# A gated cross-attention and expert layer: how block numbers reach the queues' registers

## The chip, the cores and the metric

The kernel runs on one core of one Trainium2 chip. Its time is the device time of one execution in microseconds (us). Five engines run beside each other, each with a queue of its own: TensorE (PE), VectorE (DVE), ScalarE (ACT), GpSimd (POOL) and SyncE (SP), which here does nothing but issue DMAs. A queue runs its instructions in order, and semaphores order the queues against each other.

## The reference

Rows of 32 sequences of 128 tokens go through a gated cross-attention to a context of 77 tokens, and then through a gated expert layer:

```python
x = x + jnp.tanh(g_xattn[0]) * _L0_xattn_ref(_layernorm(x), ctx_1024, ctx_1024, w_q, w_k, w_v, w_o)
x = x + jnp.tanh(g_ffn[0]) * _L0_ffn_ref(_layernorm(x), sW1, sb1, sW2, sb2, rW1, rb1, rW2, rb2, gW, gb)

# in _L0_ffn_ref: one shared expert (512 wide), and 15 routed ones (256 wide), 3 per token
shared_enc = _expert_stack(x, sW1, sb1, sW2, sb2).sum(0)
weights = jax.nn.softmax(x @ gW + gb, axis=-1)
topv, topi = jax.lax.top_k(weights, TOP_K)
gated = (jax.nn.one_hot(topi, E_ROUTER) * topv[..., None]).sum(axis=-2)
router_out = _expert_stack(x, rW1, rb1, rW2, rb2)     # gelu(x W1 + b1) W2 + b2
return shared_enc + jnp.einsum('ebtd,bte->btd', router_out, gated) + x
```

All data are float32; weights and inputs come from DRAM.

## The kernel before, in words

**Stages.** Attention for 32 sequences runs until about 198 us. The tokens are routed meanwhile: for each of two halves of the tokens (2048 tokens, three experts each) GpSimd scatters every token's row into a DRAM area of its expert (`rows_by_expert`). The expert stage then works off 64 blocks, 32 for each half, of 256 rows each. Last, GpSimd gathers each token's three result rows from DRAM (96 indirect DMAs, 48 for each half, line 683), and VectorE adds them with their gates, beside the shared expert on TensorE.

**Blocks.** Of four blocks in a row (a group, `NX = 4`), three are whole: 256 rows of one expert. The fourth is paired (`paired(u)`): two units of 128 rows, each of an expert of its own. Which rows, which expert and which place in the results a block has is known only at run time. VectorE's `table(h, 3)` computes it once for each half from small matmuls: row codes, result codes and experts of 24 whole blocks and 16 units. The codes of three whole blocks are packed into one word, those of a pair into another (`block_words`), the experts stand one by one (`block_expert`).

**What each queue does for block u.** SP: `load_rows(u)` issues the DMA of the block's rows into one of four buffers (two DMAs of 128 rows for a pair, and two more for the pair's first-layer weights, `pair_w1`, line 454); `store_rows(u - 4)` issues the DMA of a result. The order on SP is fixed by the loop behind line 550: `load_rows(u + 2)`, `store_rows(u - 4)`, and in ten iterations a store of padding rows for the second half (line 421). `load_rows(u + 2)` waits until the buffer's rows were transposed (block u - 2), `store_rows(u - 4)` until VectorE has written the result (`y_ready`). TensorE: transposes the rows of block u + 2 (line 1572), layer 1 of block u + 1 (1590 to 1592, or 1587 for a pair), layer 2 of block u (1612). ACT rounds the transposed rows and does the gelu (859); VectorE computes the rounding's rest (1124), copies whole blocks' layer 1 weights out of the resident ones (1138) and adds the second bias (1150).

**How a queue reads a number.** `value_load` reads one word from SBUF into a register. SP does this six times in a group: a word for three row codes (436), one for a pair's (445), two experts of a pair (453), a word for three result codes (556), one for a pair's (564). The codes are cut out of the words by remainder and division when the address is formed. ACT (852), VectorE (1133) and TensorE (1601) each read the five experts of a group in five loads.

## Time and profile before

| | us |
|---|---|
| median of 3 runs | 452.46 (451.43 to 453.78) |
| the profiled execution | 452.01 |
| its span, first to last instruction | 450.2 |
| busy: PE, DVE, ACT, POOL | 375.8, 281.5, 260.4, 226.8 |

The page divides the span into busy shares of the engines and follows the chain of work that ended last. SP has no busy time in these tables: loads of registers, address steps and issues of DMAs are not counted as busy, and have to be looked up by their lines, where SP's instructions stand as SPq, and those of the other sequencers as DVEq, ACTq, PEldq. A stretch is named by its start and end in us from the first instruction.

### The profile page before, as it was taken

How to read it: one execution, taken by the hardware profiler on the slowest of the kernel's cores; microseconds unless marked ns; L12 is line 12 of the kernel's file. 1: busy time of each engine (PE TensorE's matmuls, PEld its weight loads, DVE VectorE, ACT ScalarE, POOL GpSimd, SP SyncE). 2: the span in 40 equal slices, each digit the busy share in tenths (PEclk: the TensorE clock that was granted, in tenths of full speed). 3: DMA queues.
4: the chain of work that ended last, by engine and by line, in shares of the span. 5: the costliest groups of instructions: out<-in, count | busy, mean ns of one | idle time of the engine just before them, and what ended most of it. 6: DMA issues, size and time to landing. Idle time of an engine off the chain costs nothing.

```text
span 450.2 us, 12569 instructions
## 1 busy us (share of the span) xinstructions
PE 375.8 (83%) x3716; PEld 328.8 (73%) x3716; DVE 281.5 (63%) x961; ACT 260.4 (58%) x592; POOL 226.8 (50%) x245
## 2 busy tenths in 40 slices
PE   3379999999999999999887866696877788999940
PEld 1267878788888888789877866596866777999940
DVE  6256777879788897766554534264754343477962
ACT  4338989889898968776543333253544344664500
POOL 6750120367676665727745410017755454777772
PEclk9859999999999999999998888798999899999985
DMA  4669475767736484345554443345655564233322
GB/s 134 143 176 255 134 206 136 238 177 254 191 115 180 155 269 157 114 148 161 171 153 151 147 127 100 116 130 164 173 160 154 148 167 127 54 99 87 86 75 70
DMA packets 67049, 67.53 MB, mean 150 GB/s; under 512 B 9764, under 2 KB 57636, under 8 KB 66984
## 3 DMA queue, kind: packets, MB, share of 16 engines
q1 hardware_dynamic: 59544, 53.05, 40.4%
q0 software_dynamic: 6352, 13.02, 10.2%
q10 hardware_dynamic: 1088, 0.67, 0.6%
q8 instruction: 32, 0.52, 0.5%
q14 instruction: 33, 0.27, 0.2%
HBM read 38.49 MB, written 27.85 MB: 147 GB/s over the span
## 4 chain that ended last, share of the span: by engine, by line
PE 43%; SPq 12%; DMA 11%; POOL 10%; issue 9%; DVE 9%; ACT 2%; DVEq 1%; ACTq 1%; POOLq 0%
PE psum L1449 8%; POOL k_heads L683 8%; PE psum L1466 6%; DMA w_raw<-rows_by_expert 6%; PE psum L1612 5%; PE psum L1429 3%; PE psum L1587 3%; DVE max_cols L970 3%; PE psum L1572 2%; POOL q_stack L683 2%; PE psum L1396 2%; SPq L454 2%; PE psum L1439 2%; SPq L453 2%; SPq L562 2%
## 5 line engine op out<-in xcount | busy, mean ns | idle before, releaser
L621 POOL DMA_INDIRECT rows_by_expert<-xn_all,row_of x96 | 95.3, 993 | 63.8 <-ACT probs L764 23.6
L859 ACT ACTIVATE probs<-psum,b1c 128x256 f32<-128x256 f32 (+1 forms) x160 | 59.0, 430 | 44.3 <-PE psum L1592 26.5
L683 POOL DMA_INDIRECT k_heads<-outs_by_unit,back_row x60 | 57.4, 956 | 35.5 <-issue 14.6
L1612 PE MATMUL psum<-w_all,probs 128*128 x512 | 73.4, 290 | 1.0 <-DVE probs L1150 1.0
L764 ACT ACTIVATE probs<-psum 77x512 f32<-77x512 f32 x128 | 68.9, 590 | 3.0 <-PE psum L1449 1.7
L1612 PEld LDWEIGHTS psum<-w_all,probs 128*128 128x128 f32 x512 | 68.2, 206 | 1.2 <-issue 1.2
L970 DVE TENSOR_REDUCE max_cols<-psum 128x4 fp32r<-128x312 f32 x128 | 55.2, 472 | 7.3 <-PE psum L1429 6.8
L1150 DVE TENSOR_TENSOR probs<-psum,probs 128x256 f32<-128x256 f32 (+1 forms) x80 | 28.2, 369 | 49.5 <-PE psum L1612 26.4
L1572 PE MATMUL psum<-ident_sb,w_raw 128*128 128x128 f32 x128 | 27.5, 300 | 33.6 <-DMA w_raw<-rows_by_expert 32.2
L1449 PE MATMUL psum<-q_stack,k_heads 128*77 128x128 f32 x512 | 54.2, 243 | 0.8 <-ACT q_stack L756 0.5
L1449 PEld LDWEIGHTS psum<-q_stack,k_heads 128*77 128x77 f32 x512 | 43.8, 151 | 13.0 <-issue 5.6
L845 ACT ACTIVATE q_parts<-psum 128x256 fp32r<-128x256 f32 x48 | 18.5, 387 | 53.7 <-PE psum L1572 53.7
L683 POOL DMA_INDIRECT v_pad<-outs_by_unit,back_row x24 | 23.6, 985 | 46.3 <-DMA outs_by_unit<-probs 37.4
L1429 PE MATMUL psum<-k_heads,q_stack 128*128 128x312 f32 x128 | 39.1, 386 | 5.3 <-DMA q_stack<-q_split 5.2
L1572 PEld LDWEIGHTS psum<-ident_sb,w_raw 128*128 128x128 f32 x128 | 15.4, 150 | 38.0 <-DMA w_raw<-rows_by_expert 36.0
L1466 PE MATMUL psum<-probs,v_pad 128*32 128x128 f32 x1024 | 34.6, 276 | 0.4 <-DVE placed L1040 0.2
L1590 PE MATMUL psum<-q_parts,w_ring 128*128 128x256 f32 x96 | 33.3, 347 | 1.0 <-ACT probs L859 0.6
L1124 DVE TENSOR_TENSOR q_parts<-psum,q_parts 128x256 fp32r<-128x256 f32 x48 | 20.1, 421 | 22.1 <-ACT q_parts L845 21.7
L1138 DVE CAST w_ring<-w 128x512 fp32r x48 | 20.7, 432 | 17.0 <-PE psum L1592 7.8
L1466 PEld LDWEIGHTS psum<-probs,v_pad 128*32 128x32 f32 x1024 | 26.0, 109 | 6.8 <-issue 3.1
L1726 PEld LDWEIGHTS psum<-w_shared,probs 128*128 128x128 f32 x256 | 29.7, 192 | 0.6
L1726 PE MATMUL psum<-w_shared,probs 128*128 128x128 f32 x256 | 29.7, 275 | 0.0
(189 smaller groups left out, 777.6 us busy)
## 6 DMA issues: line engine op xcount, KB each, us to landing
w_raw<-rows_by_expert SPq DMA_DIRECT2D x48, 128.0 KB
outs_by_unit<-probs SPq DMA_DIRECT2D x48, 128.0 KB, 2.2
q_stack<-q_split SPq DMA_DIRECT2D x21, 256.0 KB
pair_w<-in_w_chunks SPq DMA_DIRECT2D x32, 128.0 KB
q_split<-q_parts SPq DMA_DIRECT2D x7, 512.0 KB, 4.3
k_heads<-k_split SPq DMA_DIRECT2D x90, 39.0 KB
k_split<-w_all SPq DMA_DIRECT2D x8, 312.0 KB, 2.6
x_all<-in_x SPq DMA_DIRECT2D x8, 256.0 KB, 5.9
```

What stands on the lines that cost most here:

```text
L621: nc.gpsimd.indirect_dma_start(xd[half][:, :], bass.IndirectOffsetOnAxis(ap=row_of[:, r, m:m + 1], axis=0), xn2_all[:, r * GB + m // K, :] ...
L683: nc.gpsimd.indirect_dma_start(back[j][:, k * GB + b, :], None, yd[half][0:UNITS * P, :], bass.IndirectOffsetOnAxis(ap=back_row[:, j, b * ...
L764: nc.scalar.activation(probs[0:KV, n % 2, hg * 512:(hg + 1) * 512], st_ps[hg % 2][0:KV, :], ACT.Exp, scale=SCALE).then_inc(exp_done, 1)
L859: ins = nc.scalar.activation(hid[u % 2][:, c, i * size:(i + 1) * size], psum[:, 2 + c, i * size:(i + 1) * size], ACT.Gelu, bias=b1c[:, bas ...
L970: nc.vector.tensor_reduce(max_cols[:, n % 2, hg * HQ:(hg + 1) * HQ], s_ps[hg % 2][:, 0:HQ * KP].rearrange("q (h k) -> q h k", h=HQ), AX.X, ...
L1429: nc.tensor.matmul(s_ps[hg % 2][:, 0:HQ * KP].rearrange("q (h k) -> q h k", h=HQ), q_stack[:, g % 2, hg, b * S:(b + 1) * S], k_heads[:, g ...
L1449: ins = nc.tensor.matmul(st_ps[hg % 2][0:KV, hh * S:(hh + 1) * S], k_heads[:, g % 2, hg, hh, b, 0:KV], q_stack[:, g % 2, hg, b * S:(b + 1) ...
L1466: ins = nc.tensor.matmul(a_ps[c * 32:(c + 1) * 32, half * S:(half + 1) * S], v_pad[:, g % 2, at:at + 32], probs[:, n % 2, h * S:(h + 1) * ...
L1572: ins = nc.tensor.transpose(psum[:, u % 2, c * P:(c + 1) * P], x_rows[u % NX][:, c, :], ident_sb[:])
L1590: nc.tensor.matmul(ps, w1_now[u % NX][:, 0, c, :], xs_hi[u % 2], start=True, stop=False)
L1612: ins = nc.tensor.matmul(psum[:, 4 + u % 2 * 2, b * P:(b + 1) * P], hid[u % 2][:, c, b * P:(b + 1) * P], w2_all[:, bass.ds(experts_of[u][b ...
L1726: ins = nc.tensor.matmul(psum[:, 4 + j % 2 * 2, b * P:(b + 1) * P], hid_s[j % 2][:, c, b * P:(b + 1) * P], w2_shared[:, c, :], start=c == ...
```

## The change

The words are not packed any more. `table(h, 3)` writes whole numbers into `block_table`, by group of four blocks: five row codes (three whole blocks, two units), five result codes, five experts. SP reads all fifteen numbers of a group by one load into fifteen registers (`values_load_multi_w_load_instructions`), at the first block of the group, and keeps them for `load_rows`, `store_rows` and the weights of the pair, whose two DMAs are still issued from SP. ACT, VectorE and TensorE read a group's five experts by one load each; ACT does so behind the fourth block of the group before. Where a value was tested against bounds as it was read, the new loads give a reason for no test at run time.

```diff
...
@@ -162,10 +166,8 @@
         filled = sb("filled", [P, 4])
         slot_of = sb("slot_of", [P, 4])
         block_at = sb("block_at", [P, SLOTS + NT])
-        block_code, block_out = (sb(f"block_{n}", [1, SLOTS]) for n in ("code", "out"))
-        block_pairs = sb("block_pairs", [1, 2, NW])
-        block_words = sb("block_words", [1, 2 * 4 * NW], I32)
-        block_expert = sb("block_expert", [1, 2 * SLOTS], I32)
+        block_free = sb("block_free", [1, SLOTS])
+        block_table = sb("block_table", [1, 2 * NW, 3, NX + 1], I32)
         pad_count = sb("pad_count", [1, EP])
         pad_pair = sb("pad_pair", [1, EP], I32)
         moved = sb("moved", [P, 2, E])
@@ -431,26 +433,22 @@
                     sp.wait_ge(spare_in, 4 * 16)
                 if u == 0:
                     sp.wait_ge(w1_ready, PIECES)
-                at = half * 4 * NW + v // NX
                 if v % NX == 0:
-                    word = sp.value_load(block_words[0:1, at:at + 1], min_val=0, max_val=(1 << 24) - 1)
-                    codes[u] = word % 256
-                    codes[u + 1] = word // (1 << 8) % 256
-                    codes[u + 2] = word // (1 << 16)
+                    _, codes[u // NX] = nc.values_load_multi_w_load_instructions(block_table[0:1, u // NX, :, :], engines=[mybir.EngineType.SP],
+                                                                                 min_val=0, max_val=UNIT_CODES - 1,
+                                                                                 skip_runtime_bounds_check_because=UNIT_BOUND)
                 if u >= NX:
                     sp.wait_ge(turned, u - NX + 1)
                 if not paired(u):
-                    sp.dma_start(x_rows[u % NX], xd[half][bass.ds(codes[u] * BLK, BLK), :].rearrange("(p c) d -> p c d", c=BC)).then_inc(rows_in[u % NX], 16)
+                    code = nc.s_assert_within(codes[u // NX][v % NX], 0, UNIT_CODES // 2 - 1, skip_runtime_bounds_check_because=WHOLE_BOUND)
+                    sp.dma_start(x_rows[u % NX], xd[half][bass.ds(code * BLK, BLK), :].rearrange("(p c) d -> p c d", c=BC)).then_inc(rows_in[u % NX], 16)
                     return
-                word = sp.value_load(block_words[0:1, at + NW:at + NW + 1], min_val=0, max_val=(1 << 18) - 1)
-                codes[u] = (word % 512, word // 512)
                 for i in range(2):
-                    sp.dma_start(x_rows[PAIRED][:, i, :], xd[half][bass.ds(codes[u][i] * P, P), :]).then_inc(rows_in[PAIRED], 16)
+                    sp.dma_start(x_rows[PAIRED][:, i, :], xd[half][bass.ds(codes[u // NX][PAIRED + i] * P, P), :]).then_inc(rows_in[PAIRED], 16)
                 if u >= NX:
                     sp.wait_ge(l1_done, (u - NX + 1) * CR)
                 for i in range(2):
-                    of = half * SLOTS + NF + v // NX * 2 + i
-                    e = sp.value_load(block_expert[0:1, of:of + 1], min_val=0, max_val=E - 1)
+                    e = nc.s_assert_within(codes[u // NX][2 * (NX + 1) + PAIRED + i], 0, E - 1, skip_runtime_bounds_check_because=EXPERT_BOUND)
                     sp.dma_start(pair_w1[:, i], w1_chunks[:, bass.ds(e * CR + CS, CR), :]).then_inc(pair_w1_in, 16)
 
             def load_w2(i):
@@ -547,24 +545,17 @@
             sp.wait_ge(av_done, B - 1)
             sp.dma_start(b2_all, b2.partition_broadcast(P)).then_inc(b2_in, 16)
 
-            outs = {}
+            def out_at(u, i=0):
+                return nc.s_assert_within(codes[u // NX][NX + 1 + u % NX + i], 0, OUT_CODES - 1, skip_runtime_bounds_check_because=OUT_BOUND) * P
 
             def store_rows(u):
-                half, v = divmod(u, NB)
-                at = half * 4 * NW + 2 * NW + v // NX
-                if v % NX == 0:
-                    word = sp.value_load(block_words[0:1, at:at + 1], min_val=0, max_val=(1 << 21) - 1)
-                    outs[u] = word % OUT_CODES
-                    outs[u + 1] = word // OUT_CODES % OUT_CODES
-                    outs[u + 2] = word // (OUT_CODES * OUT_CODES)
+                half = u // NB
                 sp.wait_ge(y_ready, u + 1)
                 if not paired(u):
-                    sp.dma_start(yd[half][bass.ds(outs[u] * P, BLK), :].rearrange("(p c) d -> p c d", c=BC), y_rows[u % NY]).then_inc(rows_out[u % NY], 16)
+                    sp.dma_start(yd[half][bass.ds(out_at(u), BLK), :].rearrange("(p c) d -> p c d", c=BC), y_rows[u % NY]).then_inc(rows_out[u % NY], 16)
                     return
-                word = sp.value_load(block_words[0:1, at + NW:at + NW + 1], min_val=0, max_val=(1 << 14) - 1)
-                outs[u] = (word % OUT_CODES, word // OUT_CODES)
                 for i in range(2):
-                    sp.dma_start(yd[half][bass.ds(outs[u][i] * P, P), :], y_rows[PAIRED][:, i, :]).then_inc(rows_out[PAIRED], 16)
+                    sp.dma_start(yd[half][bass.ds(out_at(u, i), P), :], y_rows[PAIRED][:, i, :]).then_inc(rows_out[PAIRED], 16)
 
             for u in range(NX, NU):
                 if u == NX:
@@ -844,12 +835,17 @@
                     act.wait_ge(l1_done, (u - 1) * CR)
                 nc.scalar.activation(xs_hi[u % 2], psum[:, u % 2, 0:BLK], ACT.Copy).then_inc(xs_hi_ready, 1)
 
+            experts_of = {}
+
+            def read_experts(q):
+                if q % NW == 0:
+                    act.wait_ge(table_ready, TABLE * (q // NW + 1))
+                _, experts_of[q] = nc.values_load_multi_w_load_instructions(block_table[0:1, q, 2, :], engines=[mybir.EngineType.Activation],
+                                                                            min_val=0, max_val=E - 1, skip_runtime_bounds_check_because=EXPERT_BOUND)
+
             def gelu(u):
                 half, v = divmod(u, NB)
-                if v == 0:
-                    act.wait_ge(table_ready, TABLE * (half + 1))
-                at = half * SLOTS + (NF + v // NX * 2 if paired(u) else v - v // NX)
-                of = [act.value_load(block_expert[0:1, at + i:at + i + 1], min_val=0, max_val=E - 1) for i in range(2 if paired(u) else 1)]
+                of = experts_of[u // NX][v % NX:v % NX + 2 if paired(u) else v % NX + 1]
                 size = BLK // len(of)
                 if u >= 2:
                     act.wait_ge(l2_done, u - 1)
@@ -872,6 +868,7 @@
             x2T_leaves(NG - 2)
             lead_rows(0)
             lead_rows(1)
+            read_experts(0)
             onT_leaves(B - 2)
             oT_leaves(B - 1)
             act.wait_ge(tanh_done, 1)
@@ -890,6 +887,8 @@
                     pad_rows(1, 10 + (u - 18) // 2)
                 if u + 2 < NU and not paired(u + 2):
                     lead_rows(u + 2)
+                if paired(u) and u + 1 < NU:
+                    read_experts(u // NX + 1)
 
             def lead_shared(j):
                 act.wait_ge(s_turned, j + 1)
@@ -1095,24 +1094,23 @@
                     nc.vector.tensor_scalar(block_at[:, SLOTS:SLOTS + NT], unit_iota, slot_of[:, 2:3], filled[:, 2:3], ALU.is_equal, ALU.mult).then_inc(at_ready, 1)
                 else:
                     dve.wait_ge(table_done, h + 1)
-                    words = block_words[:, h * 4 * NW:(h + 1) * 4 * NW].rearrange("a (n w) -> a n w", n=4)
                     code, expert, unit = (ps[0:1, i * SLOTS:(i + 1) * SLOTS] for i in range(3))
-                    nc.vector.scalar_tensor_tensor(block_out[:], code, 0.0, spare_outs, ALU.is_equal, ALU.mult).then_inc(code_step, 1)
-                    nc.vector.tensor_tensor(block_code[:], code, spare_codes, ALU.add).then_inc(code_step, 1)
-                    nc.vector.tensor_scalar(block_expert[:, h * SLOTS:(h + 1) * SLOTS], expert, float(E - 1), None, ALU.add).then_inc(table_ready, 1)
-                    dve.wait_ge(code_step, h * 4 + 1)
-                    nc.vector.tensor_tensor(block_out[:], unit, block_out[:], ALU.add).then_inc(code_step, 1)
-                    for i, (of, size, pair_size) in enumerate(((block_code, 1 << 8, 1 << 9), (block_out, OUT_CODES, OUT_CODES))):
-                        dve.wait_ge(code_step, h * 4 + 2 + i)
-                        by_word = of[:, 0:NF].rearrange("a (w k) -> a w k", k=3)
-                        by_pair = of[:, NF:SLOTS].rearrange("a (w k) -> a w k", k=2)
-                        nc.vector.scalar_tensor_tensor(words[:, 2 * i + 1], by_pair[:, :, 1], float(pair_size), by_pair[:, :, 0], ALU.mult, ALU.add).then_inc(table_ready, 1)
-                        ins = nc.vector.scalar_tensor_tensor(block_pairs[:, i], by_word[:, :, 1], float(size), by_word[:, :, 0], ALU.mult, ALU.add)
-                    ins.then_inc(code_step, 1)
-                    dve.wait_ge(code_step, h * 4 + 4)
-                    for i, (of, size) in enumerate(((block_code, 1 << 8), (block_out, OUT_CODES))):
-                        by_word = of[:, 0:NF].rearrange("a (w k) -> a w k", k=3)
-                        nc.vector.scalar_tensor_tensor(words[:, 2 * i], by_word[:, :, 2], float(size * size), block_pairs[:, i], ALU.mult, ALU.add).then_inc(table_ready, 1)
+
+                    def of_wholes(line):
+                        return line[:, 0:NF].rearrange("a (w k) -> a w k", k=PAIRED)
+
+                    def of_units(line):
+                        return line[:, NF:SLOTS].rearrange("a (w k) -> a w k", k=2)
+
+                    rows_at, outs_at, expert_at = (block_table[:, h * NW:(h + 1) * NW, i] for i in range(3))
+                    nc.vector.scalar_tensor_tensor(block_free[:], code, 0.0, spare_outs, ALU.is_equal, ALU.mult).then_inc(code_step, 1)
+                    nc.vector.tensor_scalar(rows_at[:, :, 0:PAIRED], of_wholes(code), float(SPARE // BLK), None, ALU.add).then_inc(table_ready, 1)
+                    nc.vector.tensor_scalar(rows_at[:, :, PAIRED:NX + 1], of_units(code), float(SPARE // P), None, ALU.add).then_inc(table_ready, 1)
+                    nc.vector.tensor_scalar(expert_at[:, :, 0:PAIRED], of_wholes(expert), float(E - 1), None, ALU.add).then_inc(table_ready, 1)
+                    nc.vector.tensor_scalar(expert_at[:, :, PAIRED:NX + 1], of_units(expert), float(E - 1), None, ALU.add).then_inc(table_ready, 1)
+                    dve.wait_ge(code_step, h + 1)
+                    nc.vector.tensor_tensor(outs_at[:, :, 0:PAIRED], of_wholes(unit), of_wholes(block_free[:]), ALU.add).then_inc(table_ready, 1)
+                    nc.vector.tensor_tensor(outs_at[:, :, PAIRED:NX + 1], of_units(unit), of_units(block_free[:]), ALU.add).then_inc(table_ready, 1)
 
             def trail_rows(u):
                 if paired(u):
@@ -1126,16 +1124,17 @@
             experts_of = {}
 
             def stage(u):
-                half, v = divmod(u, NB)
-                if v == 0:
-                    dve.wait_ge(table_ready, TABLE * (half + 1))
-                at = half * SLOTS + (NF + v // NX * 2 if paired(u) else v - v // NX)
-                experts_of[u] = [dve.value_load(block_expert[0:1, at + i:at + i + 1], min_val=0, max_val=E - 1) for i in range(2 if paired(u) else 1)]
+                q, at = divmod(u, NX)
+                if u % NB == 0:
+                    dve.wait_ge(table_ready, TABLE * (u // NB + 1))
+                if at == 0:
+                    _, experts_of[q] = nc.values_load_multi_w_load_instructions(block_table[0:1, q, 2, :], engines=[mybir.EngineType.DVE],
+                                                                                min_val=0, max_val=E - 1, skip_runtime_bounds_check_because=EXPERT_BOUND)
                 if paired(u):
                     return
                 if u >= NX:
                     dve.wait_ge(l1_done, (u - NX + 1) * CR)
-                nc.vector.tensor_copy(w1_now[u % NX], w1[:, :, bass.ds(experts_of[u][0] * CR + CS, CR), :]).then_inc(staged, 1)
+                nc.vector.tensor_copy(w1_now[u % NX], w1[:, :, bass.ds(experts_of[q][at] * CR + CS, CR), :]).then_inc(staged, 1)
 
             def rows_result(u):
                 dve.wait_ge(l2_done, u + 1)
...
@@ -1594,12 +1593,12 @@
             experts_of = {}
 
             def read_expert(u):
-                half, v = divmod(u, NB)
-                if v == 0:
-                    pe.wait_ge(table_ready, TABLE * (half + 1))
-                at = half * SLOTS + (NF + v // NX * 2 if paired(u) else v - v // NX)
-                of = [pe.value_load(block_expert[0:1, at + i:at + i + 1], min_val=0, max_val=E - 1) for i in range(2 if paired(u) else 1)]
-                experts_of[u] = [of[0], of[-1]]
+                q, at = divmod(u, NX)
+                if u % NB == 0:
+                    pe.wait_ge(table_ready, TABLE * (u // NB + 1))
+                if at == 0:
+                    _, experts_of[q] = nc.values_load_multi_w_load_instructions(block_table[0:1, q, 2, :], engines=[mybir.EngineType.PE],
+                                                                                min_val=0, max_val=E - 1, skip_runtime_bounds_check_because=EXPERT_BOUND)
 
             def layer2(u):
                 if u == 0:
...
```

Left out are the constants' names, a line of constants that is not needed any more (`spare_codes`), and the places where an expert's register is picked by `experts_of[u // NX]` in place of `experts_of[u]`.

## Rows read from the trace of the kernel before

**Rows 1.** Waits of TensorE, 204 to 377 us (total us, times, longest).

```profile
PE psum L1572 <- DMA w_raw<-rows_by_expert: 32.2, 17, 4.4
...
```

**Rows 2.** Waits of SP's queue, 204 to 377 us; five entries, first and last.

```profile
SPq L430 <- DMA rows_by_expert<-zeros: 1.5, 1, 1.5
...
SPq L445 <- PE psum L1572: 0.2, 1, 0.2
```

**Rows 3.** Stretches cut at row loads that begin a group; length, busy, clock.

```profile
207.51:241.56 34.05, 30.14 (x253) 28.60 (x251) 19.03 (x68) 18.05 (x49) 21.62 (x23) 1.00 0.53 161
241.56:285.57 44.01, 30.70 (x220) 28.75 (x220) 18.80 (x59) 14.46 (x39) 8.82 (x9) 0.84 0.43 130
285.57:362.21 76.64, 61.30 (x458) 58.36 (x459) 38.55 (x98) 33.02 (x90) 38.05 (x39) 0.91 0.52 152
362.21:381.83 19.62, 15.28 (x116) 13.79 (x115) 7.27 (x18) 8.84 (x24) 8.48 (x9) 1.00 0.52 151
```

Its columns: the stretch and its length, busy us of PE, PEld, DVE, ACT and POOL with their counts of instructions, the granted clock of TensorE, the DMA engines' busy share, GB/s.

**Rows 4.** Chain that ended last, 325 to 345 us: start, us, what.

```profile
328.33 0.27 SPq L436
328.61 0.03 issue
328.63 0.15 SPq L436
...
328.91 0.09 SPq L443
...
329.11 2.44 DMA w_raw<-rows_by_expert
```

**Rows 5.** SP's instructions by line: ns min/median/max, first and last start.

```profile
L436 SPq TENSOR_LOAD <-block_words x16: 265/271/391, 182.2 to 361.4; - x16
...
L453 SPq TENSOR_LOAD <-block_expert x32: 263/269/387, 187.3 to 370.3; - x32
...
L443 SPq FUSED_REGOPS  x48: 82/93/156, 182.8 to 365.7; - x48
L443 SPq MOVE w_raw<-rows_by_expert x48: 29/29/37, 183.0 to 365.8; - x48
...
L454 SPq FUSED_REGOPS  x32: 61/61/66, 187.8 to 370.9; - x32
...
L454 SPq DMA_DIRECT2D pair_w<-in_w_chunks x32: 332/333/761, 188.0 to 371.0; - x32
```

**Rows 6.** GpSimd's gathers: line 683's first kind, then the timeline from 381 us.

```profile
L683 POOL DMA_INDIRECT v_pad<-outs_by_unit,back_row x24: 940/944/1347, 301.5 to 333.2; - x24
...
381.83 0.94 POOL L683 DMA_INDIRECT k_heads<-outs_by_unit,back_row  x1 [5.70 <-DMA outs_by_unit<-probs]
...
441.11 0.94 POOL L683 DMA_INDIRECT q_stack<-outs_by_unit,back_row  x1 [0.30 <-issue]
```

**Rows 7.** TensorE's timeline, a whole block (358 to 360) and a pair (364 to 366).

```profile
358.20 1.05 PE L1612 MATMUL psum<-w_all,probs 128*128 x8
359.09 0.38 PE L1572 MATMUL psum<-ident_sb,w_raw 128*128 128x128 f32 x2
...
360.03 1.05 PE L1612 MATMUL psum<-w_all,probs 128*128 x8
...
364.98 0.44 PE L1572 MATMUL psum<-ident_sb,w_raw 128*128 128x128 f32 x2 [2.08 <-DMA w_raw<-rows_by_expert]
...
366.15 0.94 PE L1612 MATMUL psum<-w_all,probs 128*128 x7
```

**Rows 8.** TensorE's timeline: layer 2 of blocks 1 and 9.

```profile
201.22 1.05 PE L1612 MATMUL psum<-w_all,probs 128*128 x8
...
219.34 1.05 PE L1612 MATMUL psum<-w_all,probs 128*128 x8
```

**Rows 9.** Reads of experts on TensorE and VectorE, as in rows 5.

```profile
L1601 PEldq TENSOR_LOAD <-block_expert x80: 296/302/526, 196.6 to 374.4; - x80
...
L1133 DVEq TENSOR_LOAD <-block_expert x80: 298/306/558, 184.1 to 370.9; - x80
```

More of the change, by code:

```diff
@@ L56, in flamingo_kernel @@
     UNITS = LEAST + NT
+    HALF_ROWS = (E + 1) * AREA
     OUT_CODES = 128
+    UNIT_CODES = HALF_ROWS // P
+    EXPERT_BOUND = "a slot holds one of the experts"
+    UNIT_BOUND = "rows and their spares lie within a half's areas"
+    WHOLE_BOUND = "whole blocks are counted in pairs of units"
+    OUT_BOUND = "results are stored to UNITS and their spares, which OUT_CODES exceeds"
     assert UNITS + E // 2 * BC + NT <= OUT_CODES
-    HALF_ROWS = (E + 1) * AREA
     VP = 64
     ROUTE = 8
-    TABLE = 6
+    TABLE = 7
     PIECES = -(-NCH // 4)
@@ L1145, in rows_result @@
                     dve.wait_ge(b2_in, 16)
-                of = experts_of[u]
+                of = experts_of[u // NX][u % NX:u % NX + 2 if paired(u) else u % NX + 1]
                 size = BC // len(of)
@@ L1612, in layer2 @@
                         ins = nc.tensor.matmul(psum[:, 4 + u % 2 * 2, b * P:(b + 1) * P], hid[u % 2][:, c, b * P:(b + 1) * P],
-                                               w2_all[:, bass.ds(experts_of[u][b] * (CR * P) + c * P, P)], start=c == 0, stop=c == CR - 1)
+                                               w2_all[:, bass.ds(experts_of[u // NX][u % NX + (b if paired(u) else 0)] * (CR * P) + c * P, P)], start=c == 0, stop=c == CR - 1)
                 ins.then_inc(l2_done, 1)
@@ L1785 @@
     least, first_free = whole - experts // 2, half * 3 // P + units
-    spares = np.concatenate([np.full(whole, spare // size), np.full(units, spare // P),
-                             first_free + 2 * np.maximum(np.arange(whole) - least, 0), first_free + 2 * (whole - least) + np.arange(units)])
+    spares = np.concatenate([first_free + 2 * np.maximum(np.arange(whole) - least, 0), first_free + 2 * (whole - least) + np.arange(units)])
     lines = np.broadcast_to(np.concatenate([iota, iota * area]), (P, 2 * experts))
```

3 lines of the change are left out of this document (1 added, 2 removed).

## The prediction

> **What bounds the kernel now.** I read the waits first, because a busy share over 450 us mixes stages. In the expert stage (64 blocks, 204 to 377 us) TensorE's largest wait by far is for rows from DRAM: 32.2 us in 17 waits [rows 1]. A wait for a DMA is either a slow transfer or a late issue, so the second view is the waits of SP's queue, which issues these transfers: over the same 173 us SP waited for anybody in five entries only, from 1.5 down to 0.2, 4.2 us together [rows 2]. SP is the queue that never rests, and everybody else waits behind it. The third view is the clockwork: from the first row load of one group of four blocks to that of the next. Three groups take 34.05 us, the three in which SP also stores the padding rows 44.01, the seven after them 76.64, that is 10.95 each; the drain to the first gather of the second half takes 19.62 [rows 3]. TensorE is busy for 61.30 of those 76.64 us.
>
> What SP does in 10.95 us: twelve DMA issues and six reads of a word from SBUF. One read goes from 328.33 to 328.91, when the next step (the address) starts: load 0.27, then 0.15 at 328.63, then an assert and gaps, 0.58 in all [rows 4]. A row load issued at once then lands after 2.44 us [rows 4]. The pair's experts (L453) are used as they are read, with no unpacking, and have the same load (269 ns) as the packed words of L436 (271 ns) [rows 5]; so I take the 0.15 and the assert for the test of the bounds, which the change gives a reason to leave out. The unpacking is in the address step: 93 ns for a packed whole block (L443), 61 ns for a plain expert (L454) [rows 5].
>
> The end hangs on the stage: POOL idles 5.70 us for the last store, starts the second half's 48 gathers at 381.83 and the last of them at 441.11, 1.26 us apart [rows 6]. What the stage gains, the end gains.
>
> **SP, per group.** Removed: six reads, 6 x 0.58 = 3.48 us, all on the path, since SP has no idle time to hide them. Address steps: ten of twelve lose their division or remainder. Nearest row is L454's 61 ns against L443's 93; with about 25 to 32 ns each that is 0.27 us (bounds 0 and 0.32). Added: one load of 15 registers. The trace has no load of more than one register. Bounds: flat, 0.27 + 0.03 gap = 0.30; fifteen loads in a row, 15 x 0.30 = 4.5. I take 0.27 + 0.03 + 14 x 0.029 = 0.71, because the row nearest to "one more register written" is L443's MOVE at 29 ns [rows 5]; the round trip is paid once. Sum: 10.95 - 3.48 - 0.27 + 0.71 = 7.91 us per group.
>
> A rule to weigh against these rows: the Trainium skill (DMA: Bandwidth & Descriptors, section Latency and other measured facts) puts a tensor_load at a floor of about 600 ns, which unrolling amortizes. The trace disagrees on the size, 269 to 271 ns [rows 5]; an estimate by the page's 600 ns would make the six reads 6 x 0.91 = 5.5 us and the new one 1.0, and the saving larger by 1.7 us a group. It is not used.
>
> **What is late next.** TensorE. With rows present, an unpaired block takes 360.03 - 358.20 = 1.83 us at full clock; a paired one takes 366.15 - 364.98 to its layer 2, and 359.09 - 358.20 = 0.89 for that, 2.06 [rows 7]. Four: 3 x 1.83 + 2.06 = 7.55 us. The other end is the early stage, where SP still waited and TensorE and VectorE had their additional steps (last projection, routing of the late groups): blocks 1 to 9, (219.34 - 201.22) / 8 = 2.265 us, 9.06 a group [rows 8]. With SP at 7.91 and TensorE at 7.55, neither can hide the other's jitter; I take 8.2 for the seven late groups, nearer to the floor as the additional steps are mostly gone, and 8.5 for the three early ones. TensorE's floor is taken at the full clock (granted 0.84 and 0.91 in the middle stretches [rows 3]); those drops follow its waits and should mostly go, so they are no extra term.
>
> **The padding groups** stay SP's: ten padding stores and their words are not touched. 44.01 - 3 x (3.48 + 0.27 - 0.71) = 34.9.
>
> **ACT, VectorE, TensorE sequencers.** Each reads five experts per group in five loads (TensorE 302 ns, VectorE 306 ns median, plus the test) [rows 9]; after, one load of five. This I cost at nothing: TensorE's lies beside its matmuls, VectorE is busy 38.55 and ACT 33.02 of 76.64 us [rows 3]. If that cover is gone at 8.2 us a group, they lose less than before, so it can only help. The table step has three small VectorE operations fewer, twice: nothing. ACT now reads group 1's experts behind the fourth block's gelu, where only its own next gelu is queued behind it. On SP the load sits ahead of the group's first row load, so the other fourteen values are early, not late. The order of SP's issues is unchanged, and the weights of paired blocks keep both their DMAs (333 ns each [rows 5]).
>
> **The sum.** Lead-in (from the first store to 207.51): four reads go, one load comes, -4 x 0.58 + 0.71 = -1.6. Early groups: 34.05 - 25.5 = -8.5. Padding: -9.1. Late: 76.64 - 7 x 8.2 = -19.2. Drain: the word of the last pair's store is on the path, -0.6. In all -39.0. The profiled execution took 452.01 us, 1.81 over its span of 450.2, and is 0.1% under the median: 452.0 - 39.0 = **413 us**.
>
> The cover that could be gone is POOL's. The first half's 48 gathers start at 301.5 [rows 6], 16 us after the row load at 285.57 that begins the second half. After: 285.57 - 19.2 + 12 = 278.4; 48 x 1.26 = 60 us later is 338, while the last store lands near 381.8 - 39 = 343. So they still fit, by 5 us; a faster stage than forecast would be eaten here. With the flat load and 7.55 a group I get 404: that is the lower end.
>
> **Rivals.**
> *A. The load costs a full round trip per register.* Slower. For it: no row shows a multiple load. Against: only that one MOVE writes a register in 29 ns. 15 x 0.27 to 15 x 0.30 = 4.05 to 4.5: a group takes 11.25 to 11.7, 0.3 to 0.75 x 13 later, plus about 2 in the lead-in: 457 to 464, say 460. It turns slower than before from 3.48 + 0.27 = 3.75 us, 0.25 us per register.
> *B. Half a round trip per further register* (0.135): 0.30 + 14 x 0.135 = 2.2; groups 9.4, saving 1.55 x 13 + 0.6 = 21: 431.
> *C. Another queue at the early pace*, VectorE's steps in order with its extra work, or gathers slowing the row loads: 9.06 in all ten unpadded groups: -1.6 - 6.9 - 9.1 - 13.2 - 0.6 = -31: 421.
> *D. The transfers bind, not their issue.* For it: rows 1 name the DMA; against it: rows 2, and a ring of four row buffers against 2.44 us to land. Then the time stays 452. The Trainium skill's rule (DMA: Bandwidth & Descriptors, section Issuing engines are not separate DMA queues) speaks for it: issue time on a sequencer "is usually small relative to the DMA itself", so shortening it would bring little. Here twelve issues of about 0.35 us and the steps between them fill SP's whole group.
>
> **How the numbers follow.** Forecast 0.58, A 0.10, B 0.13, C 0.14, D 0.05. The range 403 to 437 holds the forecast, C and most of B. Faster by over 0.5% (about what a measurement of this kernel can tell from no change): 0.58 + 0.13 + 0.14 = 0.85; within it, D, 0.05; slower, A, 0.10.
>
> **What would show it.** One load on SP per group, with a duration: 0.3 to 0.8 us confirms the term, over 2 is B, over 3.7 is A. No assert at the block reads. The address steps of row loads near 61 ns. Group time 10.95 to about 8.2, TensorE's wait for rows from 32 us to under 10, and SP's own waits rising from 4 us in the late groups, as it now has time to spare. Gathers of the second half starting near 343 us, still 1.26 apart. I am wrong if SP is still without waits in the late groups (the load's size) or if SP waits and the group is still over 9 (another queue).

## The result and the profile after

The changed kernel takes 439.2 us (median of 436.3 to 442.5), the kernel before in the same job 451.9: a ratio of 0.971, with a 95% interval of 0.964 to 0.979. It is faster, by 2.9%, but the gain is a third of that in the forecast of 413 us, and the time lies outside the forecast's range of 403 to 437. The profiled execution of the changed kernel took 440.13 us, 1.8 over its span of 438.3.

Below: the stretches of [rows 3] in the kernel after, cut again at the row loads that begin groups 2, 5, 8 and 15 and at the first gather of the second half (same columns).

```profile
208.70:237.99 29.29, 26.99 (x234) 26.22 (x233) 17.83 (x66) 16.24 (x45) 19.71 (x21) 1.00 0.59 184
237.99:279.20 41.21, 29.30 (x233) 27.68 (x231) 18.00 (x57) 15.38 (x41) 9.84 (x10) 0.92 0.45 137
279.20:350.17 70.97, 58.16 (x462) 55.87 (x462) 38.08 (x100) 33.77 (x91) 39.13 (x41) 0.95 0.59 168
350.17:369.46 19.29, 15.17 (x106) 14.23 (x107) 6.24 (x16) 7.76 (x21) 6.95 (x8) 0.91 0.46 138
```

The seven late groups take 70.97 us for 76.64, 10.14 each where 8.2 was forecast; the padded ones 41.21 for 44.01, the early ones 29.29 for 34.05. The drain is as good as unchanged, and the lead-in (first row load to that of group 2) grew. SP's instructions by line say why (ns min/median/max, first and last start); the whole load and its eight instances from 276 us on, then the address steps that answer to those of [rows 5], and TensorE's load of five registers that answers to [rows 9]:

```profile
L437 SPq TENSOR_LOAD <-block_table x16: 1392/3256/3447, 181.3 to 346.7; - x16
L437 SPq TENSOR_LOAD <-block_table x1: 1392/1392/1392, 277.6 to 277.6; - x1
L437 SPq TENSOR_LOAD <-block_table x3: 3272/3294/3338, 285.5 to 306.5; - x3
L437 SPq TENSOR_LOAD <-block_table x3: 1665/3216/3235, 317.4 to 335.3; - x3
L437 SPq TENSOR_LOAD <-block_table x1: 3287/3287/3287, 346.7 to 346.7; - x1
...
L444 SPq FUSED_REGOPS  x48: 46/46/58, 182.7 to 352.7; - x48
L452 SPq FUSED_REGOPS  x32: 60/60/65, 186.7 to 355.4; - x32
...
L1600 PEldq TENSOR_LOAD <-block_table x16: 587/1241/1447, 196.6 to 356.0; - x16
```

The load of 15 registers was to take 0.71 us. Its median is 3.26, but it has two prices and nothing between: four instances of 1.39 to 1.67 us (groups 0, 4, 8 and 12) and twelve of 3.22 to 3.45. TensorE's load of five registers has two prices as well (0.59 to 0.78 and 1.23 to 1.45 us), and its short ones are groups 2, 6, 10 and 14. The same four are short on ScalarE (0.54 to 0.55 against 1.11 to 1.59) and on VectorE (0.59 to 0.78 against 1.18 to 1.57). The waits say that the mechanism around it did not change: the queue of SP, then TensorE's wait for rows (us in total, times, longest).

```profile
SPq L555 <- DVE probs L1149: 4.6, 4, 1.6
SPq L558 <- DVE probs L1149: 2.4, 2, 1.5
SPq L432 <- DMA rows_by_expert<-zeros: 1.3, 1, 1.3
...
PE psum L1571 <- DMA w_raw<-rows_by_expert: 26.2, 13, 4.5
```

SP still waits for next to nothing, 8.3 us in the stage against 4.2 [rows 2], and from 279.20 to 350.17, in the seven late groups, its waits have no entry at all. TensorE waits 26.2 us for rows against 32.2 [rows 1]. In the chain that ended last (start, us, what) the load stands between a store and the next row load, and the chain runs through it:

```profile
334.95 0.35 SPq L555
335.35 3.22 SPq L437
...
338.75 0.33 SPq L444
```

### The profile page after: what moved, and what is told of

Its sections match the earlier page's. It is cut to its first block, busy times and chain, and to the rows that moved or that the text cites. A ratio compares the mean times of both kernels' runs of the same rounds, so it can differ in the third digit from the quotient of the medians.

```text
span 438.3 us, 11619 instructions
## 1 busy us (share of the span) xinstructions
PE 369.2 (84%) x3716; PEld 324.5 (74%) x3716; DVE 277.7 (63%) x955; ACT 261.2 (60%) x592; POOL 226.5 (52%) x245
## 4 chain that ended last, share of the span: by engine, by line
PE 37%; SPq 21%; POOL 10%; issue 10%; DVE 8%; DMA 7%; ACT 4%; ACTq 1%; POOLq 0%; DVEq 0%
PE psum L1448 8%; SPq L437 8%; POOL k_heads L674 8%; PE psum L1465 6%; SPq L555 3%; PE psum L1428 3%; PE psum L1611 3%; DMA w_raw<-rows_by_expert 3%; DVE max_cols L969 3%; POOL q_stack L674 2%; SPq L444 2%; SPq L452 2%; PE psum L1395 2%; PE psum L1438 2%; SPq L447 2%
## 5 line engine op out<-in xcount | busy, mean ns | idle before, releaser
L674 POOL DMA_INDIRECT k_heads<-outs_by_unit,back_row x60 | 57.4, 956 | 32.8 <-issue 14.6
L1611 PE MATMUL psum<-w_all,probs 128*128 x512 | 71.2, 285 | 0.1
L1611 PEld LDWEIGHTS psum<-w_all,probs 128*128 128x128 f32 x512 | 66.4, 202 | 0.3 <-issue 0.3
L1571 PE MATMUL psum<-ident_sb,w_raw 128*128 128x128 f32 x128 | 26.8, 294 | 29.2 <-DMA w_raw<-rows_by_expert 26.2
L674 POOL DMA_INDIRECT v_pad<-outs_by_unit,back_row x24 | 23.3, 969 | 39.7 <-DMA outs_by_unit<-probs 32.2
L1589 PE MATMUL psum<-q_parts,w_ring 128*128 128x256 f32 x96 | 31.6, 329 | 1.6 <-ACT probs L855 1.6
L1428 PEld LDWEIGHTS psum<-k_heads,q_stack 128*128 128x128 f32 x128 | 21.3, 200 | 10.9 <-issue 8.7
```

Source lines behind the costliest of these rows:

```text
L674: nc.gpsimd.indirect_dma_start(back[j][:, k * GB + b, :], None, yd[half][0:UNITS * P, :], bass.IndirectOffsetOnAxis(ap=back_row[:, j, b * ...
L1428: nc.tensor.matmul(s_ps[hg % 2][:, 0:HQ * KP].rearrange("q (h k) -> q h k", h=HQ), q_stack[:, g % 2, hg, b * S:(b + 1) * S], k_heads[:, g ...
L1571: ins = nc.tensor.transpose(psum[:, u % 2, c * P:(c + 1) * P], x_rows[u % NX][:, c, :], ident_sb[:])
L1611: ins = nc.tensor.matmul(psum[:, 4 + u % 2 * 2, b * P:(b + 1) * P], hid[u % 2][:, c, b * P:(b + 1) * P], w2_all[:, bass.ds(experts_of[u // ...
```

## Experiments

Two questions were open. What sets the price of the load: the number of registers, the group's place in the order, or where its words lie? And would the time have been 413 us had the price been as forecast? Code lines below are shortened, and lines that only follow from them are left out. These are the short instances on all four engines. That was the theory: **a load of many registers is short where its first byte is a multiple of 16.**

**Aligned rows.** Every row gets 16 words; the experts go first, so that the load of five is aligned too.

```
-block_table = sb("block_table", [1, 2 * NW, 3, NX + 1], I32)
+block_table = sb("block_table", [1, 2 * NW, 16], I32)
-... values_load_multi_w_load_instructions(block_table[0:1, u // NX, :, :], engines=[SP], ...)
+... values_load_multi_w_load_instructions(block_table[0:1, u // NX, 0:15], engines=[SP], ...)
```

> The changed kernel, but each group's fifteen numbers stand in a row of 16 words (64 bytes), experts first, so that every load begins on a multiple of 16 bytes. Theory: a load of many registers costs by the register, and about twice as much when it does not begin on a multiple of 16 bytes (in the changed kernel SP's loads of groups 0, 4, 8, 12, whose byte offsets 60 q are multiples of 16, take 1.4 to 1.7 us, the other twelve 3.2 to 3.4). Then all sixteen of SP's loads take 1.4 to 1.7 us, all the five-register loads of ACT, VectorE and TensorE 0.55 to 0.8, a late group on SP 8.0 to 8.3 us, and the time is 439 - 12 x 1.75 = 418 us, or some us more if TensorE becomes the bound. Rival: every fourth load is short for another reason (its place in the program, what the DMAs do just then). Then four of sixteen are short as now, and the time stays at 437 to 441.

Measured: 417.8 us (417.0 to 419.5), a ratio of 0.928 (0.925 to 0.931) to the kernel before. SP's load, and in the second fence the late stretch:

```profile
L437 SPq TENSOR_LOAD <-block_table x16: 1385/1670/1765, 179.4 to 327.9; - x16
```

```profile
267.78:329.80 62.02, 55.84 (x457) 54.66 (x458) 37.12 (x98) 33.26 (x90) 37.59 (x39) 0.94 0.66 189
```

All sixteen are short, and a late group takes 8.86 us. The same kernel run again beside a later experiment gave 416.6 us (0.925, 0.920 to 0.929).

**The same rows, read from their second word on.** Same length of row, same instructions and same order; only the words are shifted by one, so that no load is aligned.

```
-... block_table[0:1, u // NX, 0:15] ...
+... block_table[0:1, u // NX, 1:16] ...
-expert_at, rows_at, outs_at = (block_table[..., 0 + 5 * i:5 + 5 * i] for i in range(3))
+expert_at, rows_at, outs_at = (block_table[..., 1 + 5 * i:6 + 5 * i] for i in range(3))
```

> As the run with the aligned table, but each row of 16 words is used from its second word on, so no load begins on a multiple of 16 bytes. Theory of the alignment: all sixteen of SP's loads take 3.2 to 3.4 us and all five-register loads 1.1 to 1.5; four groups lose the 1.75 us that they had, so the time is 439 + 4 x 1.75 = 446 us. Rival (the place in the program): four loads of sixteen are short, 437 to 441 us.

Measured: 444.1 us (443.1 to 445.7), 0.986 (0.982 to 0.989).

```profile
L437 SPq TENSOR_LOAD <-block_table x16: 3067/3269/3396, 180.4 to 352.4; - x16
```

```profile
282.79:355.89 73.10, 61.08 (x457) 58.79 (x458) 36.98 (x98) 33.23 (x90) 38.07 (x40) 0.88 0.56 162
```

All sixteen are long now. One word of shift is 444.1 - 417.8 = 26.3 us; sixteen loads that are 3.27 - 1.67 = 1.60 us longer make 25.6. In the seven late groups it is 73.10 - 62.02 = 11.1 us for 7 x 1.60 = 11.2. So the place of the words sets the price, not the order of the groups, and SP's queue passes it on one to one. The shift lengthens the other engines' loads of five as well (TensorE's to 1.23 to 1.51 us); the run below that undoes those loads speaks against a share of theirs.

**Loads of other lengths and places.** In the tail SP only waits for the combine before each store of the output. There further loads were put, each followed by a small transfer whose address uses the last register.

```
+for at, n in scans[j]:    # word offset in the table, registers
+    _, got = nc.values_load_multi_w_load_instructions(flat_table[:, at:at + n], engines=[SP], ...)
+    sp.dma_start(scan_d[bass.ds(got[-1] + ..., 1), :], zeros[0:1, 0:128])
```

> The changed kernel with seventeen further loads on SyncE in the tail, where it waits for the combine anyway; each load is followed by a small transfer whose address uses the last register. Alignment theory (a load is short only where its first byte is a multiple of 16): from word 0 the loads of 1, 2, 3, 4, 5, 8, 12 and 15 registers take about 0.27, 0.3, 0.4, 0.45, 0.55, 0.8, 1.15 and 1.4 us; from word 4 five take 0.55 and fifteen 1.4 us again; from words 1, 2 and 3 five take 1.1 to 1.3 and fifteen 3.1 to 3.4 us. Rival, the price hangs on the group's order or on what else runs (so the pattern of four groups was something other than the address): fifteen registers take the same from every word, near 1.4 us in this quiet tail or near 3.2. The time is 439 to 443 us, as the tail waits in any case.

The loads, one line each: from word 0 one, four, five, eight and fifteen registers; from word 1 one, five and fifteen; from word 4 five; from word 3 fifteen; from word 4 fifteen.

```profile
L580 SPq TENSOR_LOAD <-block_table x1: 288/288/288, 365.8 to 365.8; - x1
L580 SPq TENSOR_LOAD <-block_table x1: 541/541/541, 369.1 to 369.1; - x1
L580 SPq TENSOR_LOAD <-block_table x1: 765/765/765, 370.1 to 370.1; - x1
L580 SPq TENSOR_LOAD <-block_table x1: 769/769/769, 371.4 to 371.4; - x1
L580 SPq TENSOR_LOAD <-block_table x1: 1619/1619/1619, 383.5 to 383.5; - x1
L580 SPq TENSOR_LOAD <-block_table x1: 472/472/472, 388.3 to 388.3; - x1
L580 SPq TENSOR_LOAD <-block_table x1: 1233/1233/1233, 389.6 to 389.6; - x1
L580 SPq TENSOR_LOAD <-block_table x1: 3816/3816/3816, 395.2 to 395.2; - x1
L580 SPq TENSOR_LOAD <-block_table x1: 761/761/761, 406.2 to 406.2; - x1
L580 SPq TENSOR_LOAD <-block_table x1: 3797/3797/3797, 409.3 to 409.3; - x1
L580 SPq TENSOR_LOAD <-block_table x1: 1611/1611/1611, 413.5 to 413.5; - x1
```

Word 4 (16 bytes on) gives word 0's price to 10 ns, words 1 and 3 the long one, and so does word 2 (fifteen in 3.79 us): the step is 16 bytes. The long price is 0.25 us a register (3.80 / 15), close to the 0.29 of a load of one. The rival (the tail gives one price from every word) is out. The sizes were partly off: five and fifteen from an aligned word took 0.2 us more than expected, twelve 0.3, the long fifteen 0.4, and two and three from word 0 took 0.68 and 0.89 us, twice what was expected and more than four. The one execution took 438.4 us, just under the 439 to 443 expected. The sizes formed a second theory, of four words at a time.

> Sixteen further lengths and first words in the same quiet tail. Theory (from an aligned word, four words come at a time for about 0.25 us, what is left over at about 0.2 us a word; from any other word, one at a time): 6, 7, 9, 10, 11, 13 and 14 registers take about 0.9, 1.1, 1.0, 1.2, 1.4, 1.4 and 1.6 us, 16 take 1.2 to 1.4, fewer than 15's 1.6; from word 1, 2, 3, 4 and 8 registers take 0.68, 0.89, 1.1 and 2.0 us; from words 4 and 8, four take 0.54 and twelve and eight the same as from word 0 (1.2 to 1.5 and 0.77). Rival (the price goes by words alone, with one step at an aligned address): 16 take 1.7 or more, and 4 and 5 from word 1 differ from the aligned ones by a fixed 0.5 us.

Sixteen registers from word 0, four and eight from word 1, twelve from word 4 and from word 0, four and eight from word 8:

```profile
L580 SPq TENSOR_LOAD <-block_table x1: 1207/1207/1207, 371.1 to 371.1; - x1
L580 SPq TENSOR_LOAD <-block_table x1: 1028/1028/1028, 390.8 to 390.8; - x1
L580 SPq TENSOR_LOAD <-block_table x1: 2408/2408/2408, 394.5 to 394.5; - x1
L580 SPq TENSOR_LOAD <-block_table x1: 983/983/983, 403.2 to 403.2; - x1
L580 SPq TENSOR_LOAD <-block_table x1: 1501/1501/1501, 401.3 to 401.3; - x1
L580 SPq TENSOR_LOAD <-block_table x1: 497/497/497, 408.6 to 408.6; - x1
L580 SPq TENSOR_LOAD <-block_table x1: 753/753/753, 409.6 to 409.6; - x1
```

Sixteen take 1.21 us, less than the fifteen of 1.62 (one execution again, 437.7 us). Aligned, 4, 8 and 16 take 0.50 to 0.54, 0.75 to 0.77 and 1.21 us, and twelve from word 4 take 0.98: about 0.24 us for each further four. From word 1, four take 1.03 and eight 2.41, so the price of a bad place is no fixed step: it grows with the registers. That speaks for four at a time, but each length was taken once or twice, and the theory is no exact formula: twelve from word 0 took 1.49 and 1.50 us in the two runs, eleven 1.87 where 1.4 was expected, thirteen 1.20 and less than eleven, two from word 1 0.98 where 0.68 was expected. Why, is open.

An earlier form of this scan, whose loaded values were used by nothing, gave nothing on the lengths:

> The changed kernel with loads of unused registers added on SP at the end, where it waits for the combination of the results: 1, 2, 3, 4, 5, 8, 12 and 15 registers from a multiple of 16 bytes, and 1 to 5 and 15 from the words behind it. Theory: from a multiple of 16 bytes 0.13 + 0.085 us per register (1 at 0.27, 5 at 0.55, 15 at 1.4); from another word 0.2 us per register and more (5 at 1.2, 15 at 3.25), whichever of the three other words it is. Rival (the place in the program decides): the times do not go by the address, and the second load of 15 is like the first only by chance. The time of the kernel stays that of the changed one within 2 us, since SP's added work lies in its idle time.

Its added loads are not in the trace; the time was 438.5 us, with the changed kernel's own sixteen loads and their two prices once more.

**The kernel before, its bounds tests left out.** Each word is still read by a load of its own on every engine, and the words stay packed.

```
-word = sp.value_load(block_words[0:1, at:at + 1], min_val=0, max_val=(1 << 24) - 1)
+word = nc.values_load(block_words[0:1, at:at + 1], engines=[SP], min_val=0, max_val=(1 << 24) - 1, skip_runtime_bounds_check_because=...)
```

> The kernel before, with its packed words and its single loads on all engines, but without the test of the bounds behind each load. Theory: SP's queue is the bound, and the test with its assert and gaps is 0.30 of the 0.58 us of a read; six reads a group: 10.95 - 1.8 = 9.15 us a late group, 13 groups and the lead-in: 452 - 25 = 427 us, faster than the changed kernel. Rival (SP's queue is not what sets the pace; the changed kernel won by the loads of the other engines or by the order of its table): then dropping the test on SP brings little, 445 to 452 us.

Measured: 426.0 us (425.3 to 427.8), 0.944 (0.942 to 0.946).

```profile
L436 SPq TENSOR_LOAD <-block_words x16: 262/272/335, 181.0 to 337.9; - x16
```

The tests alone are worth 24.9 us (450.9 before, in that job), twice the whole change; SP's six reads at 0.28 us each make 1.7 us a group, 21.8 in thirteen groups. The edit leaves out the tests of the other engines too; that theirs count for little follows from this sum and, with aligned rows, from the run after this one. Six single reads without the test cost 6 x (0.27 + 0.03) = 1.8 us a group; the one load that replaces them in the changed kernel costs 2.9 on average: 1.1 more. Its address steps need no unpacking and give about 0.4 back, so 0.7 us a group or 9 us in thirteen are left, where the changed kernel is 439.2 - 426.0 = 13.2 us slower than this one: the sum gives most of it, not all. **The gain of the changed kernel is that of the test it leaves out; the load of many registers, laid out as it is, takes half of it back.** The Trainium skill (DMA: Bandwidth & Descriptors, section Latency and other measured facts) gives a tensor_load a floor of about 600 ns; the sixteen loads of one register above took 262 to 335 ns, so for a load from SBUF on SP the measurement decides against it.

**The other engines' reads undone.** Aligned rows, SP's load kept; ScalarE, VectorE and TensorE read each expert by a single tested load, as before the change.

```
-    if at == 0:
-        _, experts_of[q] = nc.values_load_multi_w_load_instructions(block_table[0:1, q, 0:5], engines=[PE], ...)
+    of = [pe.value_load(block_table[0:1, q, at + i:at + i + 1], min_val=0, max_val=E - 1) for i in range(2 if paired(u) else 1)]
```

> The kernel with aligned rows, but ScalarE, VectorE and TensorE read each expert number by a single tested load as before the change; SyncE alone keeps the load of many registers. Theory (those engines' loads lie beside other work): 417 to 420 us, the same as with their loads of five registers, 417.84. Rival (their loads count, TensorE's above all, which reads between two blocks' products): 18 reads fewer per engine and half at 0.3 to 0.5 us each would be given back, 424 us or more.

Measured: 418.5 us (417.4 to 422.9), 0.929 (0.921 to 0.937), the same as with aligned rows. TensorE's read and its test, and its wait for rows from 200 to 345 us:

```profile
L1588 PEldq TENSOR_LOAD <-block_table x80: 296/308/590, 198.0 to 342.1; - x80
L1588 PEldq FUSED_REGOPS  x80: 151/151/165, 198.7 to 342.4; - x80
```

```profile
PE psum L1560 <- DMA w_raw<-rows_by_expert: 8.4, 5, 3.6
```

Eighty tested reads on each of three engines are worth nothing here: what TensorE spends on them it waits less for rows (8.4 us, against 17.4 and 13.8 in the two profiled runs with its load of five).

**A smaller load.** Aligned rows; SP loads six words, with three row numbers in one, the pair's two in another, the outputs' likewise, and two experts. The address steps take them apart again.

```
-... block_table[0:1, u // NX, 0:15] ...
+... block_table[0:1, u // NX, 8:14] ...
-code = codes[u // NX][5 + v % NX]
+word = codes[u // NX][0]
+code = (word % 256, word // (1 << 8) % 256, word // (1 << 16))[v % NX]
```

> Aligned rows, and SyncE's load cut from fifteen registers to six: three row numbers in one word, the pair's two in another, the output numbers likewise, and two experts; the address steps take them apart. Theory (the load's price goes by its words, and SyncE's queue still has the largest share in the pace): the load takes 0.75 to 0.95 us for 1.4 to 1.7, unpacking gives 0.2 to 0.5 back over nine address steps, so a group loses 0.2 to 0.6 us and the time is 410 to 415 us. Rival (the next bound is already there, as with the pair's transfers on ScalarE): 416 to 419 us, as with fifteen.

> The kernel with aligned rows once more, beside the load of six registers on the same chip: 416 to 420 us.

Measured: 414.3 us (411.2 to 415.2), 0.916 (0.912 to 0.920), beside 416.6 for fifteen registers on the same chip. The load and the address step of a whole block, and in the second fence the four stretches:

```profile
L440 SPq TENSOR_LOAD <-block_table x16: 726/870/1024, 181.3 to 326.5; - x16
L448 SPq FUSED_REGOPS  x48: 82/90/156, 182.1 to 330.3; - x48
```

```profile
205.07:230.67 25.60, 25.60 (x229) 25.55 (x229) 17.41 (x66) 16.73 (x46) 19.39 (x21) 1.00 0.69 205
230.67:267.32 36.65, 28.46 (x252) 26.64 (x250) 20.12 (x70) 16.18 (x43) 11.69 (x12) 1.00 0.54 161
267.32:327.49 60.17, 54.95 (x453) 54.29 (x454) 36.97 (x98) 33.04 (x89) 36.41 (x37) 0.94 0.67 191
327.49:344.46 16.97, 14.60 (x117) 13.68 (x116) 7.37 (x19) 8.70 (x23) 10.54 (x12) 1.00 0.62 179
```

The load is 0.80 us shorter, unpacking costs 0.04 us more in each of these steps (90 ns for 46), and the time falls by 2.3 us. Every execution of this version (at most 415.2 us) is below every one of the other (at least 416.0), but by so little that the difference is likely rather than shown. It is the fastest version that was run. With a load near the one forecast (0.87 against 0.71) the time is near the forecast too.

**The pair's weights on ScalarE's queue.** Aligned rows, fifteen registers; the two transfers of the pair's first-layer weights are issued by ScalarE once it has read the experts.

```
-sp.wait_ge(l1_done, (u - NX + 1) * CR)
-sp.dma_start(pair_w1[:, i], w1_chunks[:, bass.ds(e * CR + CS, CR), :]).then_inc(pair_w1_in, 16)
+act.wait_ge(l1_done, (q * NX - 1 + 1) * CR)
+act.dma_start(pair_w1[:, i], w1_chunks[:, bass.ds(e * CR + CS, CR), :]).then_inc(pair_w1_in, 16)
```

> The kernel with aligned rows, and the pair's two transfers of first-layer weights issued from ScalarE's queue. Theory (SyncE's queue still sets the pace with aligned rows): its group loses two issues and two address steps, some 1.1 us of 8.7, so 417.84 falls to 404 to 412 us; GpSimd's gathers of the second half then come next as the floor. Rival (with aligned rows SyncE is no longer the bound, TensorE's products or the transfers are): 416 to 419 us, no change; or more, if ScalarE's wait for the products delays its rounding of the next rows.

Measured: 417.1 us (416.0 to 418.2), 0.923 (0.918 to 0.929): no change, the rival's number. The waits of SP's queue and of TensorE from 200 or 204 to 345 us, in the second fence the chain's shares by engine from its page, and in the third the late groups and the drain:

```profile
SPq L550 <- DVE probs L1152: 18.1, 21, 1.6
...
PE psum L1592 <- ACT probs L850: 10.8, 14, 1.8
...
PE psum L1574 <- DMA w_raw<-rows_by_expert: 3.9, 4, 2.1
```

```profile
PE 50%; POOL 11%; issue 8%; DVE 7%; DMA 7%; ACT 6%; SPq 5%; ACTq 4%; POOLq 0%; DVEq 0%
```

```profile
268.08:324.47 56.39, 49.48 (x424) 48.16 (x425) 35.42 (x93) 30.17 (x84) 33.97 (x35) 1.00 0.69 198
324.47:346.11 21.64, 18.15 (x147) 16.99 (x146) 9.30 (x25) 10.18 (x27) 13.08 (x15) 1.00 0.54 156
```

SP got its time: it now waits 18.1 us for results that it is to store (3.5 with aligned rows alone), and TensorE's wait for rows fell from 17.4 and 13.8 to 3.9 us. The late groups' row loads come every 8.06 us instead of 8.86, and from group 2 to group 15 the row loads gain 8.3 us (117.7 for 126.0). But the drain takes 21.64 us for 16.59 and the lead-in 24.39 for 22.73, which gives 6.7 of them back: the rows came earlier, the results hardly. TensorE waits 10.8 us for ScalarE's gelu instead, and ScalarE's queue, at 0% of the aligned kernel's chain, has 4% of this one. The wait was turned into another. Whether the gelu was late by the transfers' issue on ScalarE or would have been next in any case was not told apart.

## Why the prediction was wrong, step by step

**What bounds the kernel: right.** SP's queue and not the transfers: leaving the tests out of the reads, with not a byte of DMA changed, made 24.9 us, and one word of shift 26.3. Rival D is out. The sentence cited with it, of the Trainium skill (DMA: Bandwidth & Descriptors, section Issuing engines are not separate DMA queues), that issue time "is usually small relative to the DMA itself", agrees with the trace for one transfer: 0.33 to 0.36 us to issue, 2.44 to land [rows 4]. But rival D does not follow from it: reads, address steps and issues add up on one queue until they fill it, and the time followed them.

**The step that failed: the load's size**, the term 0.27 + 0.03 + 14 x 0.029 = 0.71 us. No row had a load of more than one register, and I took the price of a further one from the MOVE, a write to a register, as the row nearest. A register of this load is read from SBUF, and the nearest row for that was the load itself, 0.27 us. Measured: 2.9 us on average, 0.2 us a further register where the first word is not aligned (rival A's rule, below its 0.27 to 0.30), 0.1 where it is. The bounds of 0.30 to 4.5 held it; the value was chosen at the wrong end. The range of the time ended too low as well: by rival B's sum its upper end of 437 us stands for a load of about 2.6 us, little over the middle of the bounds. That the place of the words in SBUF matters stood nowhere in the prediction.

With the measured loads in its place the sum gives the time. SP's group without the load is 10.95 - 3.48 - 0.27 = 7.20 us. Late: the seven loads sum to 21.31 us, 7 x 7.20 + 21.31 = 71.7 against 70.97 measured. Early: the three loads take 8.48, 21.6 + 8.48 = 30.1 against 29.29. Padding: 8.08 in loads, 44.01 - 3 x 3.75 + 8.08 = 40.8 against 41.21. Lead-in: -4 x 0.58 + 3.4 = +1.1; it grew from 24.48 (183.03 to 207.51) to 25.80 us (182.90 to 208.70), +1.3. Drain: -0.6 against -0.3. In all -4.9 - 4.0 - 3.2 + 1.1 - 0.6 = -11.6, or 440.4 us; the profiled execution took 440.13. That close a fit is partly luck, as errors of up to 0.8 us a stretch have both signs. The late groups of the other versions follow by the same sum: 7.20 + 1.67 = 8.87 with aligned rows (8.86 measured), 7.20 + 3.27 = 10.47 with shifted ones (73.10 / 7 = 10.44).

**The rivals.** No rival fits alone. B had the nearest load (2.2 us, 431 us); A had the right rule, a price for each register near that of a load of one, with four loads in sixteen exempt from it and a price a little lower. With all sixteen long, as in the shifted rows (3.27 us), the gain is down to 1.4%, as A's turning point of 3.75 us is near.

**Address steps.** Forecast 61 ns for 93; measured 46 for the row loads and 60 for the pair's weights. By the medians, ten steps of a group went from 86 to 93 ns down to 46, and the two of the weights from 61 to 60. That is 0.43 us a group, more than the 0.27 taken and over its upper bound of 0.32.

**No test at the block reads: right**, and it was the larger part of the change, worth 24.9 us alone; the six reads' 3.48 us are the load's 0.27 and the gap's 0.03 plus a test of 0.28.

**The floors: near, and only in part tested.** With a load of 0.87 us the stretches came out at 25.60 early (25.5 forecast), 36.65 with padding (34.9), 60.17 late (57.4), 16.97 for the drain (19.0), and the lead-in lost 1.7 (1.6). That the total is so near 413 us is partly luck: late groups and padding took 4.5 us more than forecast, the drain 2.0 less. TensorE's clock drops mostly went, as forecast: its granted clock is 1.00, 1.00, 0.94 and 1.00 there, where the changed kernel has 0.91 to 0.95 in three of the four. TensorE's own floor of 7.55 us was not reached in any run: SP waits only 1.3 us in all of those late groups, so it still sets their pace at 8.60. The first half's gathers still just fit: their last starts at 340.44 and the second half's first at 344.46 us, 3.08 of them idle, where 5 us were forecast.

```profile
340.44 0.94 POOL L683 DMA_INDIRECT k_heads<-outs_by_unit,back_row  x1 [0.30 <-issue]
344.46 0.94 POOL L683 DMA_INDIRECT k_heads<-outs_by_unit,back_row  x1 [3.08 <-DMA outs_by_unit<-probs]
```

**Other engines at nothing: right**, by the run that undid them.

**The signs.** "SP without waits in the late groups (the load's size)" was the sign named for being wrong, and it is what the waits show; the load, at 2.9 us, fell under "over 2 is B". The signs of the forecast itself, TensorE waiting under 10 us for rows and SP with time to spare, came together only where the pair's weights left SP's queue, and there they gained nothing.

## What to carry to other kernels

A load of many registers from SBUF need not cost what a load of one does: on a queue that has no idle time, cost each register as a load of its own until a row shows otherwise. Let its words begin at a multiple of 16 bytes and pad the rows to such a multiple; one word of padding and a new order of the row were worth 21 us here (439.2 to 417.8). And look for what a read does beside the load: leaving out the tests of bounds that the table already keeps gave 25 us by itself.

## What was not expected of the hardware

- The place of the words: fifteen registers took 1.37 to 1.84 us from a multiple of 16 bytes and 3.07 to 3.82 from any other place, over all runs; five took 0.76 and 1.23 to 1.30 in the quiet tail.
- Sixteen aligned registers (1.21 us) are cheaper than fifteen (1.62), and four (0.54) cheaper than two (0.68) or three (0.89).
- One register cost 0.29 us from an aligned word in the tail and 0.47 from the next word, while the sixteen single reads without test shown above, whose words lie at all places, took 262 to 335 ns: the place alone does not make a single load long. Single loads of other lines on SP reached 0.55 us in that run, so the one of 0.47 may be such a case; why they are long is open.
